# Window attention on eight cores: norm sums moved to PSUM, nine-step inverse norms, and a new instruction order on four engines

## What was changed

The scratch arrays `ss`, `ra` and `rb` of the norms move from SBUF into PSUM bank 5, which also holds half of the scores; so the sums wait for `shifted`, and the masks of the next tile wait for the inverse norms. The inverse norm takes nine operations, not eight. POOL makes the tables in two halves, in the steps of two of the weight parts, ahead of `unit`; its weight part moves from behind both `unit` operations to between them. `round_x` takes one factor from SBUF. PE, ACT and DVE loops have a new order within the step; the distance in tiles between the stages stays.

```diff
-RSQRT_OPS = 8
+THIRD = 0.375 * SEED_SCALE, -1.2515 * SEED_SCALE, 1.8765 * SEED_SCALE
+NORM_OPS = 9
...
-        ss = sb("ss", [P, 2 * H])
-        ra, rb = sb("ra", [P, 2 * H]), sb("rb", [P, 2 * H])
+        ry, rw = sb("ry", [P, 2 * H]), sb("rw", [P, 2 * H])
...
+        ss, ra, rb = (ps[:, NORM_BANK, 2 * H * j:2 * H * (j + 1)] for j in range(3))
...
@@ POOL
             def weights(g):
-
-                if live(g + 1) and g == FIRST_TILE[TILES[g + 1][0]] and TILES[g][0] + 1 < LAYERS:
-                    tables(TILES[g][0] + 1)
-                if g - 1 in SPLIT_STEP:
-                    weights_low(*SPLIT_STEP[g - 1])
-
-            for g in range(-1, G + 1):
-                if live(g + 1):
-                    add_halves(g + 1, 0, 0)
+                if g in SPLIT_STEP:
+                    weights_low(*SPLIT_STEP[g])
+
+            def table_half(g):
+                if g in SPLIT_STEP and SPLIT_STEP[g][1] < 2:
+                    tables(*SPLIT_STEP[g])
+
+            for g in range(-4, G + 1):
+                if live(g + 1):
                     add_halves(g + 1, 0, 1)
                 if live(g - 1):
                     ffn_inv_deviation(g - 1)
@@
                     fold_squares(g + 1)
                     add_halves(g + 1, 1, 0)
                     add_halves(g + 1, 1, 1)
+                if live(g + 4):
+                    table_half(g + 4)
+                if live(g + 1):
                     unit(g + 1, 0)
+                if live(g + 4):
+                    weights(g + 4)
+                if live(g + 1):
                     unit(g + 1, 1)
-                weights(g)
+                if live(g + 2):
+                    add_halves(g + 2, 0, 0)
...
@@ PE
+                if live(g + 1):
+                    transpose_q(g + 1, 0)
+                    transpose_q(g + 1, 1)
+                if live(g):
+                    project_o(g, 1)
+                if live(g + 1):
+                    transpose_k(g + 1, 0)
                 if live(g + 2):
                     project(g + 2, 2)
                 if live(g + 1):
-                    transpose_k(g + 1, 0)
+                    mask_scores(g + 1)
                     transpose_k(g + 1, 1)
-                if live(g):
-                    project_o(g, 1)
-                if live(g + 1):
                     scores(g + 1, 0)
...
@@ ACT: the load of the Exp table, before behind evac_o(g + 1, 0)
+                if live(g):
+                    ffn_square(g)
+                    ffn_scale(g)
+                    load_table(ACT.Exp, g)
                 if live(g + 2):
                     square(g + 2, 3)
                     evac_v(g + 2, 0)
...
@@ DVE
+            def rsqrt_by_psum(out, y, w, s, a, b):
+
+                yield lambda: v.tensor_scalar(y.bitcast(I32), s.bitcast(I32), 1, SEED_BITS, ALU.arith_shift_right, ALU.bitwise_xor)
+                yield lambda: v.scalar_tensor_tensor(a, y, SEED_SCALE, s, ALU.mult, ALU.mult)
+                yield lambda: v.scalar_tensor_tensor(b, a, SEED_SCALE, y, ALU.mult, ALU.mult)
+                yield lambda: v.tensor_scalar(w, b, THIRD[0], THIRD[1], ALU.mult, ALU.add)
+                yield lambda: v.tensor_tensor(a, b, w, ALU.mult)
+                yield lambda: v.scalar_tensor_tensor(y, a, THIRD[2], y, ALU.add, ALU.mult)
+                yield lambda: v.scalar_tensor_tensor(a, y, -0.5, s, ALU.mult, ALU.mult)
+                yield lambda: v.tensor_tensor(b, a, y, ALU.mult)
+                yield lambda: v.scalar_tensor_tensor(out, b, 1.5, y, ALU.add, ALU.mult)
...
-                v.tensor_scalar(xs[:, g % 2, 0, :], shifted_tokens(xT, t), 1.0, 1.0, ALU.mult, ALU.mult).then_inc(xs_high, 1)
+                v.tensor_scalar(xs[:, g % 2, 0, :], shifted_tokens(xT, t), cst[:, C_ONE:C_ONE + 1], 1.0, ALU.mult, ALU.mult).then_inc(xs_high, 1)
...
                 if live(g + 1):
                     row_sums(g + 1)
                 if live(g + 2):
                     square_sums(g + 2)
                 if live(g + 1):
                     inv_sums(g + 1)
                 if live(g + 2):
                     guard_sums(g + 2)
                 if live(g):
                     ffn_gated(g, 0)
                 if live(g + 2):
                     inv_norms(g + 2, 0)
...
```

More of the change, by code:

```diff
@@ L49 @@
 PARTS = 3
-SPLIT_STEP = {FIRST_TILE[L] - 5 + j: (L, j) for L in range(1, LAYERS) for j in range(PARTS)}
+SPLIT_STEP = {FIRST_TILE[L] + j: (L, j) for L in range(1, LAYERS) for j in range(PARTS)}
 EDGE = N - FIRST
@@ L150, in program @@
         fxn, fsq, fdiag = (sb(n, [P, P]) for n in ("fxn", "fsq", "fdiag"))
-        fvar, frs, exponent = (sb(n, [P, 1]) for n in ("fvar", "frs", "exponent"))
+        fvar, frs, exponent, guard = (sb(n, [P, 1]) for n in ("fvar", "frs", "exponent", "guard"))
         yout = sb("yout", [P, OUT_TILES, D])
@@ L320, in _ @@
                 move_v(g)
-                if g - 2 in SPLIT_STEP and SPLIT_STEP[g - 2][0] + 1 < LAYERS:
-                    split, j = SPLIT_STEP[g - 2]
+                if g + 2 in SPLIT_STEP and SPLIT_STEP[g + 2][0] + 1 < LAYERS:
+                    split, j = SPLIT_STEP[g + 2]
                     load_wqkv(split + 1, j)
@@ L339, in _ @@
             pool.memset(exponent[:, :], -0.5).then_inc(cleared, 1)
+            pool.memset(guard[:, :], NORM_GUARD).then_inc(cleared, 1)
             pool.wait_ge(in_cst, 16)
@@ L348, in weights_low, with tables @@
                 pool.tensor_tensor(part(wlo[L % 2], j), part(wraw, j), part(whi[L % 2], j), ALU.subtract).then_inc(w_low, 1)
-            def tables(L):
+            def tables(L, h):
                 after(pool, rotated, 4 * (LAST_TILE[L - 2] + 1) if L > 1 else 0)
-                pool.tensor_tensor(tabl[L % 2][:, :, :], tab[:, :, :], scl[:, L:L + 1, :].broadcast_to([P, NT, 4 * DH]), ALU.mult).then_inc(tabs_ready, 1)
+                r = slice(2 * h, 2 * h + 2)
+                pool.tensor_tensor(tabl[L % 2][:, r, :], tab[:, r, :], scl[:, L:L + 1, :].broadcast_to([P, 2, 4 * DH]), ALU.mult).then_inc(tabs_ready, 1)
             def add_halves(g, j, x):
@@ L398, in _ @@
             pool.wait_ge(in_tab, 16)
-            tables(0)
+            for h in range(2):
+                tables(0, h)
             pool.wait_ge(k_unit, GROUPS)
@@ L480, in _ @@
             act.wait_ge(x3h_trans, 1)
-            act.wait_ge(cleared, 5)
+            act.wait_ge(cleared, 6)
             for half in range(2):
@@ L508, in evac_k @@
             def evac_k(g, b, a):
-                act.wait_ge(k_trans, 2 * g + b + 1)
-                act.wait_ge(k_carried, g + 1)
+                if a == 0:
+                    act.wait_ge(k_trans, 2 * g + b + 1)
+                if a == 0 and b == 0:
+                    act.wait_ge(k_carried, g + 1)
                 r = slice(DH * a, DH * a + DH)
@@ L552, in _ @@
             act.wait_ge(f_bias, 2)
-            for g in range(-3, G):
+            for g in range(-5, G):
+                if live(g):
+                    evac_o(g, 1)
+                if live(g + 1):
+                    evac_q(g + 1, 0)
+                if live(g + 2):
+                    square(g + 2, 1)
+                if live(g + 1):
+                    evac_q(g + 1, 1)
+                    evac_k(g + 1, 0, 0)
+                    evac_k(g + 1, 0, 1)
+                if live(g + 2):
+                    square(g + 2, 2)
+                if live(g + 1):
+                    evac_k(g + 1, 1, 0)
+                    evac_k(g + 1, 1, 1)
+                if live(g):
+                    ffn_square(g)
+                    ffn_scale(g)
+                    load_table(ACT.Exp, g)
                 if live(g + 2):
@@ L560, in _ @@
                     load_table(ACT.Gelu, g)
+                    ffn_gelu(g, 0)
                 if live(g + 1):
@@ L563, in _ @@
                 if live(g):
-                    ffn_gelu(g, 0)
+                    ffn_gelu(g, 1)
+                    ffn_gelu(g, 2)
                 if live(g + 2):
                     evac_v(g + 2, 1)
-                if live(g):
-                    ffn_gelu(g, 1)
-                    ffn_gelu(g, 2)
-                weights(g)
+                    carry_k(g + 2)
                 if live(g + 1):
                     evac_p(g + 1, 1)
-                if live(g + 2):
-                    carry_k(g + 2)
+                if live(g + 5):
+                    weights(g + 5)
                 if live(g + 1):
                     evac_o(g + 1, 0)
-                if live(g):
-                    load_table(ACT.Exp, g)
                 if live(g + 3):
                     square(g + 3, 0)
-                if live(g + 1):
[L582 to L594, removed]
-                if live(g + 1):
-                    ffn_square(g + 1)
-                    ffn_scale(g + 1)
         @block.tensor
@@ L685, in project @@
             def project(g, c):
-                pe.wait_ge(xs_low, g + 1)
-                pe.wait_ge(w_low, PARTS * TILES[g][0] + 1 + c // 2)
+                if c == 0:
```

(93 more changed lines are left out.)

## The computation

```python
def attn_layer(x, Wqkv, qs, ksc, Wo):
    q, k, v = jnp.split(x @ Wqkv, 3, -1)          # 16 heads of 64 each
    q = l2norm(q) * qs                            # t / max(|t|, 1e-12)
    k = l2norm(k) * ksc
    q = q * cos * scale + rotate_half(q) * sin * scale
    k = k * cos * inv + rotate_half(k) * sin * inv
    return local_attention(q, k, v) @ Wo          # softmax over own and previous window

def ffn_layer(x, g, bln, W1, b1, W2, b2):
    xn = (x - mu) / jnp.sqrt(var + 1e-05) * g + bln
    a, gate = jnp.split(xn @ W1 + b1, 2, -1)
    return a * gelu(gate) @ W2 + b2

for i in range(6):
    x = attn_layer(shift_tokens(x), ...) + x
    x = ffn_layer(shift_tokens(x), ...) + x
```

## Where the time went without the edit

| | |
|---|---|
| time, 3 runs | 508.33 us median (507.85 to 543.08) |
| profiled execution | 509.51 us, span 506.7 us, cores 500.3 to 506.7 us |
| PE busy | 422.7 us (83%) |
| PE weight loads | 336.9 us (66%) |
| DVE busy | 381.4 us (75%) |
| ACT busy | 330.8 us (65%) |
| POOL busy | 318.9 us (63%) |
| POOL unit, L375 (x40) | mean 1904 ns, 67.9 us idle before them, released by DVE rn L952 |
| POOL wlo, L348 (x18) | mean 2384 ns |

### One profiled run, no edit

One profiled execution on the slowest core, in us unless ns is written; L12 is line 12 of the kernel. 1 busy time (PEld: TensorE's weight loads), 2 busy tenths in 40 slices (PEclk: granted clock), 3 DMA queues, 4 the chain that ended last, 5 costly groups with the idle time before them and its releaser, 6 DMA issues.

```text
span 506.7 us, 12194 instructions; the slowest of 8 cores (500.3 to 506.7 us)
## 1 busy us (share of the span) xinstructions
PE 422.7 (83%) x4595; PEld 336.9 (66%) x4595; DVE 381.4 (75%) x818; ACT 330.8 (65%) x595; POOL 318.9 (63%) x227
## 2 busy tenths in 40 slices
PE   2545943589899999899999899998999899999784
PEld 2334832367677778677787777786777687787573
DVE  4489964767878878878878778879789788789432
ACT  2450012257778778778878778887788787787652
POOL 1065520668796677877877966977976977666300
PEclk9996755689999999999999999999999999999985
DMA  7960001735254234553353552444541641341300
GB/s 173 263 215 1 0 10 30 235 70 126 85 125 121 90 84 118 178 126 92 117 128 96 172 145 75 102 127 169 125 126 43 169 118 52 85 118 50 85 1 16
DMA packets 24777, 54.03 MB, mean 107 GB/s; under 512 B 2800, under 2 KB 6896, under 8 KB 24720
## 3 DMA queue, kind: packets, MB, share of 16 engines
q1 hardware_dynamic: 24720, 53.26, 38.6%
HBM read 42.43 MB, written 10.81 MB: 105 GB/s over the span
## 4 chain that ended last, share of the span: by engine, by line
PE 50%; POOL 19%; DVE 12%; issue 12%; ACT 3%; DMA 2%; SPq 1%; POOLq 0%; DVEq 0%
PE ps L716 11%; PE ps L711 9%; POOL u L362 6%; PE ps L762 6%; PE ps L824 6%; PE ps L804 6%; PE ps L861 4%; POOL u L375 4%; PE ps L870 3%; POOL wlo L348 2%; DMA tr<-in_x 2%; POOL frs L380 2%; POOL sq L368 2%; POOL fdiag L385 2%; PE ps L842 1%
## 5 line engine op out<-in xcount | busy, mean ns | idle before, releaser
L1106 DVE TENSOR_TENSOR tr<-ps,tabl 128x1024 f32<-128x1024 f32 x80 | 96.2, 1222 | 40.2 <-ACT sq L492 40.1
L375 POOL TENSOR_TENSOR u<-u,rn 128x1024 f32<-128x1024 f32 x40 | 75.3, 1904 | 67.9 <-DVE rn L952 67.9
L362 POOL TENSOR_TENSOR u<-tr 128x512 f32<-128x512 f32 x80 | 100.5, 1280 | 25.1 <-DVE tr L1106 25.1
L492 ACT ACTIVATE sq<-ps 128x512 f32<-128x512 f32 x80 | 48.0, 600 | 62.7 <-PE ps L711 61.8
L711 PE MATMUL ps<-whi,xs 128*128 128x512 f32 x240 | 78.4, 409 | 0.0
L711 PE MATMUL ps<-wlo,xs 128*128 128x512 f32 x120 | 57.3, 478 | 9.1 <-DVE xs L1095 7.7
L711 PEld LDWEIGHTS ps<-whi,xs 128*128 128x128 f32 x240 | 47.8, 199 | 6.9
L516 ACT ACT_TABLE_LOAD x40 | 51.3, 1283 | 0.7
L368 POOL TENSOR_TENSOR sq<-sq 128x1024 f32<-128x1024 f32 x20 | 47.5, 2375 | 3.7 <-ACT sq L492 3.7
L512 ACT ACTIVATE kT<-ps 64x512 f32<-64x512 f32 x80 | 47.2, 590 | 2.2 <-PE ps L716 0.8
L348 POOL TENSOR_TENSOR wlo<-wraw,whi 128x1024 fp32r<-128x1024 f32 x18 | 42.8, 2384 | 5.4 <-DVE u L1030 5.4
(11 more groups left out here) (172 smaller groups left out, 861.6 us busy)
## 6 DMA issues: line engine op xcount, KB each, us to landing
vf<-v_scratch SPq DMA_DIRECT2D x80, 256.0 KB, 5.0
v_scratch<-vs SPq DMA_DIRECT2D x20, 512.0 KB, 2.6
wraw<-in_wqkv SPq DMA_DIRECT2D x18, 512.0 KB, 4.5
wo<-in_wo SPq DMA_DIRECT2D x6, 512.0 KB, 5.9
w<-in_w SPq DMA_DIRECT2D x6, 341.0 KB, 6.3
vf<-in_w SPq DMA_DIRECT2D x5, 341.0 KB, 9.9
w<-in_w SPq DMA_DIRECT2D x6, 192.0 KB, 6.6
tr<-in_x SPq DMA_DIRECT2D x3, 256.0 KB, 11.7
```

The source lines that it names most:

```text
L362: pool.tensor_tensor(uh[:, j, :, :, lo], th[:, j, :, 0, :, lo], th[:, j, :, 1, :, hi], ALU.add).then_inc(added, 1)
L375: pool.tensor_tensor(x, x, rn[:, g % 2, j * H:(j + 1) * H].unsqueeze(2).broadcast_to([P, H, DH]), ALU.mult).then_inc((q_normed, k_normed)[ ...
L492: act.activation(sq[:, c * 512:c * 512 + 512], ps[:, QK_BANK[c], :], ACT.Square).then_inc(squared, 1)
L1106: v.tensor_tensor(tr[:, c, :, :].rearrange("p s (h d) -> p s h d", d=DH), q, cs, ALU.mult).then_inc(rotated, 1)
```

## Timing with the edit

The edit cost 4.3% of the run time.

The kernel after takes 529.45 us (median of 4 runs, 529.05 to 531.38), the kernel before 511.06 us beside it. The ratio is 1.0431, with a 95% interval of 1.041 to 1.0451: slower. One of the four runs of the kernel before fell into a slower state (543.08 us) and lifts its median, so the ratio is taken from the fast runs alone.

A forecast was written before the change was run, and what follows sets the result against it. A loop through all engines, almost as tight as PE, was taken as the bound: 2.2 us in 15 steps, 33 us, less perhaps 6 from tables and about 5 from ACT and weightless steps, gives +22: 530 us, between 503 and 545.

The forecast's parts named there:

- a loop is almost as tight as PE: Loop through all engines between two k multiplications: 18.9 us of a step of about 19.1, some 0.3 slack.
- The weight part inside: POOL's weight part, between the q and k multiplications in 15 of 20 steps, adds 2.4 us to the loop.
- The masks between the transposes of k: Two masks, 0.59 us together, move between PE's transposes of k and add about 0.4 us to the loop.
- The inverse norms: DVE's inverse-norm chain: shorter guard, added ninth operation and reciprocal, net about -0.3 us in the loop.
- the reciprocal: In DVE's inverse norms: counted as entering the loop, at 0.25 us.
- the guard: DVE operation in the inverse norms, 0.86 us before; should fall to some 0.2 us in PSUM.
- the ninth operation: In DVE's inverse norms: an added operation of 0.19 us.
- The tables: POOL's tables, now made in its idle 3.43 us, give back perhaps 6 us.
- The 5 us from ACT's table load and the steps without weights: ACT's Exp table load moves into idle time; with the five steps without weights, about 5 us come back.
- The strongest way to the other side: DVE finishes inverse norms some 2 us earlier, hiding the weight part; most of PE's 22.6 us gaps close: about 494 us.

## Afterwards

### Why the prediction was right, and which of its terms were mis-sized

The main cause: POOL's weight part of 2.37 us, hidden before in POOL's wait for the feed-forward's variance, now stands between the multiplications of q and k by their inverse norms, inside the loop of dependences that sets the length of a step. With that one placement undone the changed kernel took 495.95 us and not 529.45; with that placement alone made in the kernel before, it took 541.9 us and not 508.6.

- **That a loop is almost as tight as PE held, with a reading to correct.** The prediction said that a loop through all engines, from one k multiplication over transposes, scores, variance, fold and inverse norms to the next, was 18.9 us long in a step of about 19.1, so that about 0.3 us of slack were left. The 18.9 us are the distance between two turns, not the shortest that the loop can be. With the weight part placed between the multiplications in the old kernel, where PE does stand waiting for the k multiplication, the first stretch took 5.42 us and not 5.60; by that the old loop was 18.71 us at the least, and the slack 0.43. In the kernel before the loop was not yet the limit (PE waited 1.4 us in all for the multiplications); in the kernel after it was (28.0 us), with a step of 20.81. That shares of busy time say little here is seen in every engine being less busy in the slower kernel.
- **The weight part inside held:** 2.4 us forecast, 2.33 measured (the q and k multiplications took 3.77 us together, 6.10 with it between).
- **The masks between the transposes of k were sized too large:** 0.4 us forecast, 0.29 measured (5.42 to 5.71 from the k multiplication to the inverse deviation, PE waiting for the multiplication in both). The other exchange in that stretch, a projection of the next tile in the place of an output projection, had been taken as even, and no run separates the two.
- **The inverse norms were sized too small a gain:** about -0.3 us forecast (the three figures given for it make -0.22), -0.52 measured (5.90 to 5.38). The mis-sized term is the reciprocal: its 0.25 us were counted as new, but in the kernel before it already stood ahead of the sums, which started 0.32 us behind the fold and now start 0.04 us behind it, with the reciprocal after them. What is left is the guard (0.86 to 0.17 us) and the ninth operation (0.18 us), -0.51 together. With the sums back in SBUF the guard was 1.17 us again in the median, and the kernel took 560.4 us. The Trainium skill, "SBUF — State Buffer", section "SBUF: two separate sides", says that a GpSimd instruction and a VectorE one in a two-port mode or with two SBUF inputs contend for one port pair, locked for a whole instruction, while the loser stands still. This trace agrees: both stalled operations ended 0.04 us behind POOL's running instruction.
- **Hence most steps with a weight part** grew by 1.67 us (19.14 to 20.81), not 2.2: 2.33 + 0.29 - 0.52, less 0.43 of slack. 14 of them lie in the 19 intervals, and four of those had carried a whole table before. In five of the 14 (those in which POOL makes no half table) the inverse norms came 0.25 us later than in the rest; the kernel before had such steps too, and its slack hid them.
- **The tables** were sized nearly right: 6 us forecast; the kernel before had four steps of 20.39 us among those of 19.14, 5.0 us in all, and the kernel after has none.
- **The 5 us from ACT's table load and the steps without weights were too much:** the five remaining intervals gave back 1.4 us together (0.4 in each of the three full steps). That the moved load of the Exp table brought any of it was argued from ACT's idle time and isn't shown.
- **The clock was left out.** In three steps PE's gap of 2.02 us was followed by a fall of the granted clock to 0.50, and they took 22.57 us, 1.5 more than the two steps of 21.06 us that have the same work: about 4.5 us.
- **So the sum was better than its parts.** It gave +22 us, against +22.6 between the same points of the two traces: 14 steps of 1.67 more (23.4), 1.2 for the late inverse norms, 4.5 for the clock, less 5.0 for the tables and 1.4 in the other five. The prediction had 33 us of loss and 11 of gain, and the traces have about 29 and 6: two terms sized too high offset each other, and a clock that was not in the sum filled a part. The direction and the mechanism were right; that the time came out so near is in part luck.
- **The strongest way to the other side** was that inverse norms would be ready 2 us earlier and hide the weight part. They were ready 0.5 us earlier in the loop. What it said of PE's gaps did hold once the weight part was out: PE was busy for 96.09 of 100 us, and the time was 495.95 us.

### What to carry to other kernels

In a software pipeline with engines that keep their order, follow one instruction back to its own previous turn and add up the loop, each stretch as short as it is when nothing else holds it up (the plain distance between two turns is always a whole step); work that only fills an engine's wait is free in one slot and costs its full length in the next slot. Ask of each moved instruction whether the engine waits for something right behind it (it is hidden) or whether something waits for the engine right behind it (it is on the loop). And a large change can hold a gain and a loss at once: here one placement of three lines cost more (33 us) than all the rest brought (12.6 us against the kernel before), so test the pieces apart before the whole is dropped.

### What the runs showed of the hardware

- A VectorE operation of 32 columns on SBUF can take as long as the GpSimd instruction beside it. With the sums in SBUF, over all eight cores, each of the 160 guards ran beside a POOL instruction and ended 0.035 to 0.044 us behind its end, 1.17 us long in the median. Of the 160 integer seeds of the square root, the 80 beside a POOL instruction ended the same way (1.05 us in the median, up to 1.19), and the 80 without one took 0.17 us. With the sums in PSUM the guard (0.17 us), the seed (0.18) and the next operation, which reads one array in each memory (0.18), kept their length with POOL running beside them. The operations with two SBUF inputs in the chain took 173 to 193 ns on average, but none of them ever ran beside a POOL instruction, so whether that form stands still too isn't tested here.
- Gaps of PE of the same 2.02 us were followed by a fall of the granted clock in some steps and by none in others of the same kernel on the same core (in the changed kernel on core 0, the gap that ended at 372.23 us was, the one that ended at 246.86 us was not). In the kernel before, whose loop has no such gap, the clock of core 7 stayed at 1.00 from 105 to 480 us, and the steps were 19.11 to 19.37 us, apart from those with a table and the last two; with the weight part moved between its multiplications, the clock fell in seven steps of one core, which grew to 22.6 us and more. The Trainium skill, "TensorE: Matmul & The Clock Gate", Part 1, names 1.2 GHz as the idle and 2.4 GHz as the busy level; the rows of these kernels agree with the two levels, 0.50 and 1.00.
- With the sums in SBUF two cores of one die, 2 and 3, had a granted clock of 0.81 from 130 to 280 us. A step with a half table took 23.48 us there on core 2, and 22.61 us on the same core at a clock of 1.00.
